# A fused recurrent-attention and FFN kernel: a place of its own for each stage of each chunk, and the order laid anew

### What does this kernel compute?

```python
# per batch element b (one core each); S=1024, D=512, NH=8, DH=64, F=2048, G=128
def _mlstm_cell(q, k, v, igate_w, igate_b, fgate_w, fgate_b, ln_scale):
    ifg = jnp.concatenate([q, k, v], axis=-1)
    ig = (ifg @ igate_w.T + igate_b).T
    fg = (ifg @ fgate_w.T + fgate_b).T
    log_f = jax.nn.log_sigmoid(fg)
    cs = jnp.cumsum(log_f, axis=1)
    fg_mat = cs[:, :, None] - cs[:, None, :]
    log_D = jnp.where(tril, fg_mat, -jnp.inf) + ig[:, None, :]
    max_log_D = jnp.max(log_D, axis=-1, keepdims=True)
    qk = jnp.einsum('hsd,htd->hst', qh, kh) / np.sqrt(DH)
    C = qk * jnp.exp(log_D - max_log_D)
    normalizer = jnp.maximum(jnp.abs(C.sum(-1, keepdims=True)), jnp.exp(-max_log_D))
    h = jnp.einsum('hst,htd->hsd', C / (normalizer + EPS), vh)   # heads joined again: (S, D)
    return (h - mean(h)) / jnp.sqrt(var(h) + LN_EPS) * ln_scale

def ffn(x):                                    # w = (q - 128) * scale of its group of 128 rows
    h = (x - mu) * jax.lax.rsqrt(var + EPS) * ln_gamma + ln_beta
    y = jax.nn.silu(h @ w1 + fc1_bias)         # (S, 512) @ (512, 2048)
    return x + 0.5 * (y @ w2 + fc2_bias)       # (S, 2048) @ (2048, 512)

x = x + _mlstm_cell(_layernorm(x), ctx, ctx, ...)
x = x + ffn(_layernorm(x))
```

### Which lines change?

START_AT now has an entry for every stage of chunks 2 to 7 and for gate steps 2 and 3, so that END, STAGE and GATE no longer decide anything. All places are also set again, most within a few ticks of where they were. With them go the offsets of two FFN steps (the entry "y" is read nowhere), the counts of unused matmuls (WARM 72 to 66, AGAIN 57 to 58, FILL 24 to 18), the units in LOW_DVE (10 to 15), and the order in which the loads of x, w1 and w2 are issued. Cut to its core:

```diff
-START_AT = {   # chunks 0 and 1 (and gate steps 0 and 1) only; the rest by END[c] + STAGE[stage][c % 2]
+START_AT = {   # a place for each stage of each chunk, 0 to 7
...
-    ("exps", 0): -96, ("upd", 0): -94, ("weigh", 0): -92, ("fl", 0): -92, ("exp", 1): -90,
+    ("exps", 0): -96, ("rside", 1): -96, ("h", 0): -96, ("fl", 0): -94, ("upd", 0): -92, ("weigh", 0): -90,
...
-    ("norm", 0): -74, ("h_stats", 0): -72, ("hs", 0): -68, ("hint", 1): -58, ("hout", 1): -58, ("h", 1): -56,
+    ("norm", 0): -78, ("h_stats", 0): -78, ("h", 1): -73, ("hs", 0): -72, ("hint", 1): -58, ("hout", 1): -58,
...
+    ("coef", 2): 83, ("h_stats", 3): 84, ("G_act", 2): 84, ("h_rstd", 3): 85, ("hn", 2): 85, ("hs", 3): 87,
+    ("cum", 2): 89, ("hT", 2): 90, ("hfull", 2): 90, ("gmax", 2): 92, ("side_a", 2): 92, ("hlo", 2): 94,
+    ("hhi", 2): 97, ("o_rstd", 3): 98, ("x1", 3): 99, ("side_b", 2): 99, ("exps", 2): 102, ("o_stats", 3): 103,
+    ("side_c", 2): 104, ("lin", 2): 104, ("hn", 3): 106, ("coef", 3): 108, ("fl", 2): 108, ("rside", 4): 109,
...
 FFN = {
-    "part0": 0, "part1": 8, "part2": 11, "part3": 15, "tanh": 17, "y": 2, "yhi": 25, "ylo": 24, "fc2": 38, "z": 40,
-    "low": 33,
+    "part0": 0, "part1": 8, "part2": 11, "part3": 15, "tanh": 17, "y": 19, "yhi": 24, "ylo": 23, "fc2": 38, "z": 40,
+    "low": 34,
 }
-W1_AT, W1_STEP = -80, 4
-W2 = {"bc": -42, "raw": -37, "hi": -15, "lo": -1}
+W1_AT, W1_STEP = -80, 1
+W2 = {"bc": -42, "raw": -37, "hi": -15, "lo": 0}
 WARM = {
-    ("T", 0): 14, ("T", 1): 6, ("score", 1): 1, ("T", 2): 6, ("arg", 0): 5, ("arg", 1): 7, ("hT", 0): 5,
-    ("score", 0): 6, ("hn", 1): 3, ("side_b", 0): 1, ("q_norm", 2): 3, ("x_stats", 2): 2, ("hhi", 0): 3,
-    ("stile", 0): 1, ("q_norm", 0): 3, ("decay", 1): 1, ("o_stats", 0): 2, ("G_act", 0): 1, ("state", 1): 2,
+    ("T", 0): 14, ("T", 1): 6, ("score", 1): 1, ("T", 2): 6, ("arg", 0): 5, ("arg", 1): 9, ("hT", 0): 5, ("hT", 1): 2,
+    ("score", 0): 3, ("hn", 1): 3, ("h_stats", 1): 2, ("side_b", 0): 1, ("q_norm", 2): 2, ("q_norm", 0): 3,
+    ("decay", 1): 1, ("wq", 0): 2, ("hfull", 0): 1,
 }
-LOW_DVE = [1, 3, 6, 14, 15, 20, 22, 23, 29, 31]
+LOW_DVE = [1, 3, 6, 7, 8, 9, 15, 17, 19, 20, 21, 26, 28, 29, 31]
 FILL = {
-    (7, 0): 14, (15, 0): 10,
+    (7, 0): 14, (15, 0): 4,
 }
-AGAIN = {1: 4, 2: 4, 3: 1, 7: 4, 8: 6, 9: 3, 10: 10, 11: 8, 12: 11, 13: 6}
-KEYS_AHEAD, VALUES_AHEAD = -50, -30
+AGAIN = {1: 4, 2: 2, 3: 3, 4: 1, 7: 2, 8: 8, 9: 1, 10: 10, 11: 12, 12: 10, 13: 4, 15: 1}
+KEYS_AHEAD, VALUES_AHEAD = -12, -4
...
             load_x(2)
+            load_x(3)
             load_w1(0)
-            load_x(3)
+            load_w1(1)
             load_w2(0)
+            load_w1(2)
+            load_x(4)
             load_w2(1)
-            load_w1(1)
-            load_w1(2)
             load_k(1)
-            load_x(4)
             load_w1(3)
-            load_w1(4)
+            load_w2(2)
             load_x(5)
             load_v(1)
-            load_w2(2)
+            load_w1(4)
             load_w1(5)
...
             load_w2(3)
+            load_x(6)
             load_w2(4)
             load_w2(5)
+            load_x(7)
             load_w2(6)
             load_w2(7)
-            load_x(6)
-            load_x(7)
```

More of the change, by code:

```diff
@@ L26 @@
 START_AT = {
[L27 to L36, removed]
@@ L42 @@
-    ("hlo", 0): -12, ("hhi", 1): -12, ("state", 1): -10, ("hlo", 1): -2, ("r", 0): 10, ("r", 1): 38,
+    ("q_norm", 0): -292, ("wq", 0): -287, ("x_rstd", 0): -254, ("T", 0): -254, ("T", 1): -244, ("x_stats", 0): -238,
+    ("T_act", 0): -204, ("G_k", 0): -195, ("x_stats", 1): -172, ("q_norm", 1): -166, ("x_rstd", 1): -166,
+    ("G_q", 0): -163, ("T_act", 1): -156, ("G", 0): -150, ("stile", 0): -150, ("x_rstd", 2): -146,
+    ("q_norm", 2): -144, ("G_act", 0): -142, ("score", 0): -140, ("T", 2): -140, ("x_rstd", 3): -140,
@@ new lines @@
+    ("x_stats", 2): -136, ("x_stats", 3): -134, ("T_act", 2): -132, ("T", 3): -128, ("kg", 0): -128, ("cum", 0): -124,
+    ("gmax", 0): -120, ("kg", 1): -120, ("side_a", 0): -116, ("side_b", 0): -116, ("arg", 0): -116,
+    ("q_norm", 3): -114, ("T_act", 3): -106, ("side_c", 0): -104, ("rside", 0): -104, ("exp", 0): -104,
+    ("lin", 0): -102, ("arg", 1): -102, ("ET", 0): -102, ("score", 1): -100, ("exps", 0): -96, ("rside", 1): -96,
+    ("h", 0): -96, ("fl", 0): -94, ("upd", 0): -92, ("weigh", 0): -90, ("fac", 0): -90, ("exp", 1): -88,
@@ new lines @@
+    ("ln_bc", 0): -86, ("h_rstd", 0): -86, ("weigh", 1): -84, ("hout", 0): -82, ("ln_sb", 0): -80, ("state", 0): -78,
+    ("norm", 0): -78, ("h_stats", 0): -78, ("h", 1): -73, ("hs", 0): -72, ("hint", 1): -58, ("hout", 1): -58,
+    ("x1", 0): -56, ("norm", 1): -52, ("o_rstd", 0): -50, ("hn", 0): -48, ("decay", 1): -47, ("inter", 1): -43,
+    ("o_stats", 0): -43, ("h_stats", 1): -42, ("h_rstd", 1): -41, ("G", 1): -40, ("G_act", 1): -39, ("coef", 0): -36,
+    ("hs", 1): -34, ("hfull", 0): -32, ("x1", 1): -29, ("hT", 0): -28, ("o_stats", 1): -24, ("hhi", 0): -20,
@@ new lines @@
+    ("upd", 1): -20, ("hn", 1): -16, ("hT", 1): -15, ("coef", 1): -14, ("hfull", 1): -14, ("o_rstd", 1): -13,
+    ("hhi", 1): -12, ("x_stats", 4): -12, ("state", 1): -11, ("x_rstd", 4): -11, ("hlo", 0): -5, ("hlo", 1): -2,
+    ("q_norm", 4): 0, ("cum", 1): 5, ("gmax", 1): 11, ("side_a", 1): 11, ("r", 0): 13, ("exps", 1): 17,
+    ("side_b", 1): 19, ("side_c", 1): 21, ("lin", 1): 23, ("fl", 1): 24, ("T", 4): 27, ("rside", 2): 27,
+    ("ET", 1): 27, ("decay", 2): 28, ("T_act", 4): 29, ("kg", 2): 29, ("fac", 1): 31, ("exp", 2): 35,
@@ new lines @@
+    ("inter", 2): 36, ("r", 1): 38, ("arg", 2): 38, ("hint", 2): 39, ("x_stats", 5): 40, ("score", 2): 41,
+    ("x_rstd", 5): 44, ("weigh", 2): 44, ("h", 2): 47, ("norm", 2): 47, ("q_norm", 5): 48, ("rside", 3): 48,
+    ("hout", 2): 48, ("T_act", 5): 50, ("upd", 2): 50, ("state", 2): 51, ("T", 5): 53, ("inter", 3): 56,
+    ("exp", 3): 58, ("arg", 3): 59, ("score", 3): 60, ("kg", 3): 61, ("hint", 3): 61, ("decay", 3): 63,
+    ("h_rstd", 2): 64, ("weigh", 3): 65, ("h_stats", 2): 68, ("hs", 2): 68, ("norm", 3): 71, ("state", 3): 73,
@@ new lines @@
+    ("upd", 3): 74, ("h", 3): 75, ("hout", 3): 76, ("x1", 2): 76, ("o_rstd", 2): 79, ("o_stats", 2): 81, ("G", 2): 82,
+    ("coef", 2): 83, ("h_stats", 3): 84, ("G_act", 2): 84, ("h_rstd", 3): 85, ("hn", 2): 85, ("hs", 3): 87,
+    ("cum", 2): 89, ("hT", 2): 90, ("hfull", 2): 90, ("gmax", 2): 92, ("side_a", 2): 92, ("hlo", 2): 94,
+    ("hhi", 2): 97, ("o_rstd", 3): 98, ("x1", 3): 99, ("side_b", 2): 99, ("exps", 2): 102, ("o_stats", 3): 103,
+    ("side_c", 2): 104, ("lin", 2): 104, ("hn", 3): 106, ("coef", 3): 108, ("fl", 2): 108, ("rside", 4): 109,
@@ new lines @@
+    ("x_stats", 6): 113, ("hfull", 3): 113, ("kg", 4): 114, ("hT", 3): 114, ("ET", 2): 114, ("x_rstd", 6): 117,
+    ("decay", 4): 117, ("hhi", 3): 117, ("fac", 2): 118, ("exp", 4): 119, ("inter", 4): 120, ("hint", 4): 121,
+    ("q_norm", 6): 122, ("arg", 4): 122, ("score", 4): 122, ("weigh", 4): 123, ("hlo", 3): 126, ("r", 2): 128,
+    ("norm", 4): 129, ("r", 3): 129, ("h", 4): 130, ("hout", 4): 131, ("upd", 4): 133, ("state", 4): 134,
+    ("T_act", 6): 140, ("T", 6): 140, ("h_stats", 4): 148, ("hs", 4): 150, ("h_rstd", 4): 154, ("rside", 5): 158,
@@ new lines @@
+    ("inter", 5): 159, ("o_rstd", 4): 161, ("x1", 4): 161, ("hint", 5): 165, ("arg", 5): 165, ("exp", 5): 165,
+    ("score", 5): 166, ("o_stats", 4): 166, ("hn", 4): 167, ("kg", 5): 168, ("x_rstd", 7): 170, ("coef", 4): 170,
+    ("weigh", 5): 171, ("hlo", 4): 171, ("decay", 5): 172, ("hfull", 4): 172, ("hT", 4): 173, ("hhi", 4): 174,
+    ("q_norm", 7): 175, ("x_stats", 7): 177, ("upd", 5): 177, ("h", 5): 178, ("norm", 5): 178, ("hout", 5): 182,
+    ("T", 7): 183, ("state", 5): 185, ("h_rstd", 5): 185, ("T_act", 7): 190, ("h_stats", 5): 191, ("hs", 5): 195,
@@ new lines @@
+    ("x1", 5): 201, ("r", 4): 203, ("o_rstd", 5): 207, ("o_stats", 5): 209, ("hn", 5): 211, ("G", 3): 211,
+    ("coef", 5): 215, ("G_act", 3): 215, ("hlo", 5): 217, ("cum", 3): 217, ("hT", 5): 221, ("hfull", 5): 221,
+    ("gmax", 3): 221, ("side_a", 3): 221, ("hhi", 5): 223, ("r", 5): 228, ("side_b", 3): 228, ("side_c", 3): 229,
+    ("exps", 3): 230, ("lin", 3): 232, ("fl", 3): 237, ("rside", 6): 239, ("fac", 3): 242, ("ET", 3): 242,
+    ("hint", 6): 243, ("decay", 6): 244, ("kg", 6): 245, ("inter", 6): 247, ("arg", 6): 249, ("exp", 6): 250,
@@ new lines @@
+    ("score", 6): 250, ("weigh", 6): 254, ("h", 6): 257, ("norm", 6): 258, ("upd", 6): 259, ("hout", 6): 259,
+    ("state", 6): 264, ("h_rstd", 6): 273, ("h_stats", 6): 278, ("hs", 6): 279, ("rside", 7): 287, ("inter", 7): 287,
+    ("o_rstd", 6): 289, ("x1", 6): 290, ("arg", 7): 292, ("hint", 7): 293, ("o_stats", 6): 294, ("exp", 7): 295,
+    ("hn", 6): 295, ("coef", 6): 296, ("score", 7): 297, ("kg", 7): 299, ("weigh", 7): 300, ("decay", 7): 301,
+    ("hT", 6): 301, ("hfull", 6): 301, ("hlo", 6): 301, ("hhi", 6): 302, ("state", 7): 303, ("h", 7): 307,
@@ L43 @@
```

(3 more changed lines are left out.)

### What does the profiler show before the change?

One profiled execution on the slowest core, in us unless ns is written; L12 is line 12 of the kernel. 1 busy time (PEld: TensorE's weight loads), 2 busy tenths in 40 slices (PEclk: granted clock), 3 DMA queues, 4 the chain that ended last, 5 costly groups with the idle time before them and its releaser, 6 DMA issues.

```text
span 275.5 us, 4947 instructions; the slowest of 8 cores (273.6 to 275.5 us)
## 1 busy us (share of the span) xinstructions
PE 262.2 (95%) x1774; PEld 220.4 (80%) x1774; DVE 201.2 (73%) x491; ACT 172.6 (63%) x286; POOL 113.7 (41%) x136
## 2 busy tenths in 40 slices
PE   6899999998999996999999997999999999999995
PEld 5586867887888874789889785888898888888883
DVE  2758799898776899757886859659959767755652
ACT  1533577859978478695758588963675674536340
POOL 6410323732989853453654621604418130231110
PEclk9999999999999999999999999999999999999999
DMA  6999997300000000000170000000210000100002
GB/s 172 248 310 270 312 281 228 117 2 1 0 24 16 2 0 0 4 0 2 38 191 3 1 2 0 0 2 0 79 39 0 0 2 0 71 9 0 4 0 76
DMA packets 15390, 17.27 MB, mean 63 GB/s; under 512 B 884, under 2 KB 11252, under 8 KB 15366
## 3 DMA queue, kind: packets, MB, share of 16 engines
q1 hardware_dynamic: 15078, 16.65, 20.7%
q10 hardware_dynamic: 288, 0.31, 0.4%
HBM read 14.86 MB, written 2.10 MB: 62 GB/s over the span
## 4 chain that ended last, share of the span: by engine, by line
PE 60%; DVE 19%; issue 6%; DVEq 6%; POOL 4%; DMA 2%; ACT 2%; POOLq 0%
PE ZZ L1009 25%; PE YY L982 16%; DVE ybuf L683 5%; PE SA L1183 3%; PE SC L1161 2%; DMA xr<-x 2%; PE SC L1018 2%; PE SC L1135 2%; PE SC L1026 2%; DVE g_r L718 1%; PE YY L953 1%; PE SA L1192 1%; DVE xr L943 1%; DVE w_raw L934 1%; DVEq L710 1%
## 5 line engine op out<-in xcount | busy, mean ns | idle before, releaser
L683 DVE SCALAR_TENSOR_TENSOR ybuf<-YY,ccol,ybuf 128x256 f32<-128x256 f32 x192 | 83.7, 477 | 27.6 <-PE YY L982 24.3
L982 PE MATMUL YY<-hhi,w 128*128 128x256 f32 x256 | 68.9, 291 | 5.2 <-DVE ybuf L683 5.1
L982 PE MATMUL YY<-hlo,w 128*128 128x256 f32 x256 | 65.7, 280 | 0.0
L517 ACT ACTIVATE ybuf<-YY,ccol 128x256 f32<-128x256 f32 x64 | 32.7, 562 | 51.8 <-PE YY L982 51.6
L982 PEld LDWEIGHTS YY<-hhi,w 128*128 128x128 f32 x256 | 48.1, 188 | 13.4 <-DVE ybuf L683 8.4
L418 POOL TENSOR_TENSOR ylo<-yfull,yhi 128x512 fp32r<-128x512 f32 x22 | 28.5, 1298 | 61.5 <-ACT yhi L532 61.5
L1009 PE MATMUL ZZ<-w2h,yhi 128*128 128x512 f32 x128 | 51.4, 402 | 0.2 <-POOL ylo L418 0.2
L982 PEld LDWEIGHTS YY<-hlo,w 128*128 128x128 f32 x256 | 48.1, 188 | 4.1
L1009 PE MATMUL ZZ<-w2h,ylo 128*128 128x512 f32 x128 | 50.6, 395 | 0.0
L1009 PE MATMUL ZZ<-w2l,yhi 128*128 128x512 f32 x128 | 50.1, 392 | 0.0
L1009 PEld LDWEIGHTS ZZ<-w2h,ylo 128*128 128x128 f32 x128 | 24.0, 188 | 5.5
(11 more groups left out here) (143 smaller groups left out, 440.9 us busy)
## 6 DMA issues: line engine op xcount, KB each, us to landing
w_raw<-q SPq DMA_DIRECT2D x16, 512.0 KB, 11.3
kT<-ctxT SPq DMA_DIRECT2D x4, 512.0 KB, 6.4
vaug<-ctx SPq DMA_DIRECT2D x8, 256.0 KB, 5.6
out<-xr SPq DMA_DIRECT2D x8, 256.0 KB, 2.1
xr<-x SPq DMA_DIRECT2D x7, 256.0 KB, 10.7
xr<-x ACTq DMA_DIRECT2D x1, 256.0 KB, 5.9
staged<-gate_wT SPq DMA_DIRECT2D x1, 96.0 KB
ccol<-cols ACTq DMA_DIRECT2D x1, 44.0 KB, 5.9
```

The lines of the kernel that those rows point to most:

```text
L517: last = act.activation(ybuf[:, u % 2, js], ypsum[0][:, js], ACT.Identity, bias=b1c[:, j:j + 1], scale=s1c[:, j:j + 1])
L683: last = dve.scalar_tensor_tensor(out=acc, in0=ypsum[k % 2][:, js], scalar=s1c[:, k * NJ + j:k * NJ + j + 1], in1=acc, op0=ALU.mult, op1=A ...
L982: last = pe.matmul(ypsum[k % 2][:, js], w1[:, k, j * P:(j + 1) * P], ht[:, n % 2, k, :], start=ht is hhi, stop=ht is hlo)
```

### What were the times without the change?

| | |
|---|---|
| time, median of 3 | 277.13 us |
| profiled execution: time, span of the slowest core | 277.27 us, 275.5 us |
| TensorE (PE) busy | 262.2 us, 95% |
| VectorE (DVE) busy | 201.2 us, 73% |
| ScalarE (ACT) busy | 172.6 us, 63% |
| GpSimd (POOL) busy | 113.7 us, 41% |

### Did it help?

Slower: a run takes 0.84% more time than it did.

The changed kernel takes 279.37 us (median of 4, 278.71 to 280.09) against 277.08 us before: a ratio of 1.0084, with a 95% interval of 1.0058 to 1.0111. It is slower, and outside the predicted range of 273.4 to 277.8 us. Executions more than 1.5% above the fastest of the same kernel, or with the cores of one die slowed at a lower clock, are left out of all ratios and counts.

What follows compares the result with a forecast made beforehand. TensorE was taken to bound the kernel, busy 262.2 of 275.5 us. From 277.1 us, less 1.1 (idle time), 0.4 and 0.3 (unused matmuls), plus 0.3 (VectorE's low halves), came 275.6 us, range 273.4 to 277.8 us.

Steps and rivals of the forecast that it cites:

- fewer unused matmuls early in the prologue "give nothing": Prologue outside the stretch from first chunk's end to tick 0: VectorE and loads set the pace; fewer matmuls change nothing.
- The order of the later key and value loads and stores stays as it was.: Later key and value loads and stores: their order was said to be unchanged; no time was counted for it.
- Five more low halves on VectorE, priced at 0.3 us as busy time: VectorE, near its limit in the gate stretches: 5 x 0.68 = 3.4 us more work, counted as 0.3 us lost.
- The way to a slower kernel that I had named: Before fc1's parts near 105 us: half of VectorE's extra 3.4 us becomes TensorE waits, 278.6 us; slower had chance 0.25.
- A quarter of TensorE's 4.3 us of idle time back from the two stretches: FFN, 105 to 115 and 165 to 175 us: new places around gate step 2 give back 1.1 us.
- Three fewer fillers between the first chunk's end and tick 0, counted at 0.4 us: On the chain there, WARM drops from 17 to 14: 0.75 us if nothing fills the gap, 0.4 us counted as gain.
- Six fewer fillers of 256 columns near 165 us, counted at 0.3 us: FILL near 165 us: dropping six matmuls is free where TensorE waits anyway; 0.3 us counted as gain.

### Why was the prediction wrong?

The forecast was 275.6 us, faster; measured were 279.37 us, slower by 0.84% (0.58 to 1.11%).

- **The main cause, and the step that failed: fewer unused matmuls early in the prologue "give nothing".** I held that where the prologue goes at VectorE's pace, taking out TensorE's fillers is free. It is not: the new counts have eight fewer 512-column fillers before the first arg matmuls, TensorE stands idle there for 1.4 to 2.8 us, and in 6 of 32 core spans the granted clock then falls, in the trace to 0.50 (1.2 GHz). From the first arg matmul to fc1 such a core takes 29.4 us, the others 27.8 to 27.9. The kernel's time is its slowest core's: with a fall on some core (three executions) it took 279.21 to 280.09 us, and 278.71 in the one execution without. The new counts alone on the old kernel cost 0.54% (0.31 to 0.77%), 278.41 us, with a fall in each of six executions; six fillers put back into the changed kernel took its ratio from 1.0084 to 1.0028. The page had said that the clock was full in every slice; I read it as a fact of the kernel, and it was bought with those matmuls. The Trainium skill, "TensorE: Matmul & The Clock Gate", section "HAM oscillation — how this bites in real kernels", describes a matmul kernel whose waits for loads send the engine back to its lower clock. This trace agrees in kind, with a wait for VectorE in place of a load: idle from 22 to 24 us, 0.50 at 26 to 28.
- **A few ticks of new place, taken as harmless or as gain: the second cause, and not much smaller.** On the slowest core of the trace, 1.1 of the 2.2 us more are lost in the prologue and 1.1 in the FFN. Moving chunk 5's residual addition from tick 201 to 205, in the kernel with six fillers put back and the value load of chunk 5 ahead of two stores, took the ratio from 1.0042 to 0.9991, 0.51%. At 201 it begins together with a low half on GpSimd, takes 1.84 to 1.89 us in place of 0.75 on every core there, and fc1 takes 213.4 us in place of 212.3. This was in no part of my argument. The Trainium skill, "SBUF — State Buffer", section "Who interferes with whom", says that a VectorE instruction with two SBUF inputs contends with a GpSimd instruction that reads SBUF, and that the port pair which the two share is an exclusive lock. The trace agrees: one is lengthened by 1.13 us, or the other by 0.55.
- **"The order of the later key and value loads and stores stays as it was."** It did; its times did not. Matmuls of chunk 5 that were moved by three ticks now stand ahead of the last fc2 matmul of the first pair, the second store and the value load behind it are issued about 0.7 us later, and TensorE, which now asks for kg about 0.7 us sooner, waits 0.3 to 1.1 us for it on five of eight cores. The two places are read from the traces as the reason; no run moves them back. With the load put ahead of the stores the wait was gone, but that edit alone left the time at 278.08 us. In one execution with six fillers put back the wait reached 2.3 us on a core, its clock fell to 0.50 there, and the kernel took 283.49 us.
- **Five more low halves on VectorE, priced at 0.3 us as busy time.** Their busy time did come (VectorE 201.2 to 204.8 us), and I looked for its cost in front of fc1's additions. Nothing of it shows there: VectorE's additions made TensorE wait 5.1 us in all, before and after, on a core without the collision. The way to a slower kernel that I had named, about half of the 3.4 us of extra work ending as such waits, 278.6 us, came near the measured time by luck: it was not this mechanism (and 277.1 us with half of 3.4 are 278.8).
- **A quarter of TensorE's 4.3 us of idle time back from the two stretches, near 110 and 170 us, in which gate steps load VectorE.** Nothing came: on a core at the same pace the same four windows hold 4.57 us of idle time against 4.00, and the five waits for VectorE in them are 4.35 us against 4.24. Places moved by two ticks did not change who ends last there.
- **Three fewer fillers between the first chunk's end and tick 0, counted at 0.4 us.** WARM's entries there, and the fillers in the traces, go from 16 to 14, not from 17 to 14, and they gave nothing: with the new counts alone a core at full clock takes 28.1 to 28.2 us from the first arg matmul to fc1, as before. The changed kernel takes 27.8 to 27.9, a gain of 0.3 us that is due to some other part of the change.
- **Six fewer fillers of 256 columns near 165 us, counted at 0.3 us.** Nothing: they were the room that a wait for VectorE then took. On core 4 ten took 1.31 us before, the four left take 0.63 us with a wait of 0.78 us behind them, and the fc1 matmuls on both sides stand 2.67 us apart in both kernels. The 0.4 to 0.5 us by which undisturbed cores of the changed kernel are shorter between the fc1 matmuls (211.9 us against 212.3 to 212.5) come on that core near 152 us, where TensorE no longer waits for a low half on GpSimd. By the trace that is a gain of the new places, where I had not looked for one; no run takes it apart.

With all three repairs (six fillers, the addition, the load) the rest of the change, nearly all of its new places and counts, gives 276.75 us, ratio 0.9991 (0.9982 to 1.0001): no gain that these runs can tell from none. How the 0.84% splits stays rough. The fillers were worth 0.56% on the changed kernel and 0.03% on top of the early load, where few executions had lost their clock; a median over 4 to 10 executions depends on how many of them had. And the late load sometimes spares a core the collision. Why a wait for the side tables is 1.4 us on some cores and up to 2.8 on others, no run here shows.

### What carries over to other kernels?

A filler matmul is not idle time to be harvested: before one is taken out, look at what TensorE waits for next, and whether the gap that opens comes with a fall of the granted clock, on all cores and over several executions, not only on the one shown. When an order is laid anew, compare the durations of single instructions core by core: an instruction that takes two values (0.75 and 1.88 us) pointed to the collision between VectorE and GpSimd here, and one place moved by a few ticks can be worth more than the rest of the order. A load that stands behind a store in a queue inherits everything that the store waits for; follow that chain to its end, since the instruction that stands in front (here a low half) need not be the one that is waited for. Look also at the executions that fall out of the median: one of them showed a second place where the clock falls.

### What did the runs show of the hardware that was not expected?

- Waits of the same length did and did not end in a fall of the clock: with the new counts alone all eight cores waited 1.8 us at the same place, and two of them fell. In the three traces with this gap, none of nine waits of 1.4 us was followed by a fall, four of eleven of 1.8 to 1.9 us were, and all four of 2.6 to 2.9 us. A fall cost 1.2 to 1.5 us up to fc1 on six cores and 2.7 to 3.0 on two.
- Who pays in the collision is settled within hundredths of a microsecond. In the changed kernel VectorE's addition was long when its recorded start lay 0.04 to 0.05 us ahead of GpSimd's, and short at 0.05 to 0.06; with the load in time the starts lay 0.00 to 0.03 us apart and it was long on all 16 cores of two traces.
- Being in time can cost: with the late value load three of eight cores needed 211.9 us between the fc1 matmuls, free of the long addition and of the wait; with the load in time, and nothing else changed, all eight took 213.3 to 213.5. That the late load shifts GpSimd's work against VectorE's is the reading that fits; the order of single starts behind it was not followed.
